# Expert and row numbers loaded eight at a time, deeper block buffers, and a wider spacing of the last unit's chain

### What does this kernel compute?

```python
x = layernorm(x + local_attention(x))     # x: 8 x 512 x 128, 16 heads of 8, window of 128 keys, causal
# second layer: a pre-norm block, then an outer norm
h = ln(x) * g1 + b1
x_resid = x + causal_attention(h)         # 16 heads, full causal over 512
xf = (ln(x_resid) * g2 + b2).reshape(4096, 128)
top_w, top_i = top_k(softmax(xf @ w_gate), 2); top_w /= top_w.sum(-1)
for e in range(8):                        # 8 experts, 128 -> 512 -> 128
    gate_e = where(top_i == e, top_w, 0).sum(-1)
    out += gate_e * (gelu(xf @ w1[e] + b1[e]) @ w2[e] + b2[e])
y = layernorm(x + out + x_resid)
```

### What was edited?

Experts (on VectorE and TensorE) and first rows (on SyncE) are no longer read one by one, where they are used, but eight in one load at the start of each group of eight blocks, into registers that are kept; VectorE loaded each expert twice before, in `copy_first` and in `finish`, and now once. The row buffers go from 8 to 12, the output buffers from 4 to 8. The first four copies of weights move from the start of the loop into the last unit, at its step 13. The places of the last unit's chain move apart, and its eight scatters go into eight turns in a row instead of every second one.

```diff
-X_DEPTH = 8
+X_DEPTH = 12
-Y_DEPTH = 4
+Y_DEPTH = 8
+AT_ONCE = 8
-CHAIN = {"values": (0, 1), "copy": 1, "turn": 3, "on": 4, "out": 5, "moments": 6, "variances": 7, "root": 8, "apply": 9, "xf": 10,
-         "logits": 11, "copy_rows": 12, "choose": 12, "gap": 13, "rank": 14, "place": 14, "weigh": 15, "plan": 16, "send": 17, "tails": 30}
-SEND_EVERY = 2
+CHAIN = {"values": (0, 1), "copy": 1, "turn": 3, "on": 5, "out": 7, "moments": 8, "variances": 10, "root": 11, "apply": 12, "xf": 14,
+         "logits": 16, "copy_rows": 17, "choose": 18, "gap": 20, "rank": 20, "place": 20, "weigh": 22, "plan": 24, "send": 24, "tails": 28}
+        def words(table_of, n, last, engine, largest):
+            return dict(zip(range(n, last), nc.values_load_multi_w_load_instructions(
+                table_of[0:1, n:last], engines=[engine], min_val=0, max_val=largest, skip_runtime_bounds_check_because=reason)[1]))
+        def group_end(n):
+            return min(n + AT_ONCE, EARLY_BLOCKS if n < EARLY_BLOCKS else BLOCKS)
+        def starts_group(n):
+            return (n if n < EARLY_BLOCKS else n - EARLY_BLOCKS) % AT_ONCE == 0
 # SyncE, load_block
-                first = nc.values_load(block_row[0:1, n:n + 1], engines=[mybir.EngineType.SP], min_val=0, max_val=TABLE_ROWS - BLK)
-                sp.dma_start(block_x[i], table[bass.ds(first, BLK), :]).then_inc(bx_in[i], 16)
+                if starts_group(n):
+                    first_rows.update(words(block_row, n, group_end(n), mybir.EngineType.SP, TABLE_ROWS - BLK))
+                sp.dma_start(block_x[i], table[bass.ds(first_rows[n], BLK), :]).then_inc(bx_in[i], 16)
 # GpSimd
-                j, between = divmod(n + Y_LAG + 1 - CHAIN["send"], SEND_EVERY)
-                if 0 <= j < CHOICES and between == 0:
-                    send(B - 1, j)
+                if 0 <= n + Y_LAG + 1 - CHAIN["send"] < CHOICES:
+                    send(B - 1, n + Y_LAG + 1 - CHAIN["send"])
 # VectorE
+            def copy_first(n):
+                if starts_group(n):
+                    expert_of.update(words(block_expert, n, group_end(n), mybir.EngineType.DVE, E - 1))
+                if n >= W_DEPTH:
+                    dve.wait_ge(hidden_ready, n - W_DEPTH + 1)
+                nc.vector.tensor_copy(block_w[n % W_DEPTH], pack[:, bass.ds(expert_of[n], 1), PACK_W1:FIRST]...).then_inc(w_ready, 1)
+                    if it == LAST and k == 13:
+                        dve.wait_ge(planned, 1)
+                        dve.wait_ge(moe_w, E * 16)
+                        dve.wait_ge(score_filled, BEFORE[LAST])
+                        for n in range(W_DEPTH):
+                            copy_first(n)
-            def expert_of(n):
-                return nc.values_load(block_expert[0:1, n:n + 1], engines=[mybir.EngineType.DVE], min_val=0, max_val=E - 1)
 # VectorE, finish
-                second_bias = pack[:, bass.ds(expert_of(n), 1), PACK_B2:PACK].rearrange("p e c -> p (e c)")
+                second_bias = pack[:, bass.ds(expert_of[n], 1), PACK_B2:PACK].rearrange("p e c -> p (e c)")
-                if m + 1 < BLOCKS:
+                if W_DEPTH <= m + 1 < BLOCKS:
                     copy_first(m + 1)
 # TensorE
-                if m >= Y_LAG:
-                    expert = nc.values_load(block_expert[0:1, m - Y_LAG:m - Y_LAG + 1], engines=[mybir.EngineType.PE], min_val=0, max_val=E - 1)
+                if m >= Y_LAG and starts_group(m - Y_LAG):
+                    expert_of.update(words(block_expert, m - Y_LAG, group_end(m - Y_LAG), mybir.EngineType.PE, E - 1))
```

More of the change, by code:

```diff
@@ L411, in build @@
         DVE_TILES = [range(share * TILES + 5, (share + 1) * TILES) for share in range(SHARES)]
+        def words(table_of, n, last, engine, largest):
+            reason = "the plan limits every block's expert and first row to these values"
+            return dict(zip(range(n, last), nc.values_load_multi_w_load_instructions(
[4 more added lines that the diff above has]
+            return (n if n < EARLY_BLOCKS else n - EARLY_BLOCKS) % AT_ONCE == 0
         block = ctx.enter_context(nc.Block())
@@ L499, in load_block @@
                     sp.wait_ge(y_out[i], n // X_DEPTH * 16)
-                first = nc.values_load(block_row[0:1, n:n + 1], engines=[mybir.EngineType.SP], min_val=0, max_val=TABLE_ROWS - BLK)
-                sp.dma_start(block_x[i], table[bass.ds(first, BLK), :]).then_inc(bx_in[i], 16)
+                if starts_group(n):
+                    first_rows.update(words(block_row, n, group_end(n), mybir.EngineType.SP, TABLE_ROWS - BLK))
+                sp.dma_start(block_x[i], table[bass.ds(first_rows[n], BLK), :]).then_inc(bx_in[i], 16)
+            first_rows = {}
             sp.wait_ge(moe_w, E * 16)
@@ L1163, in _ @@
             PARTS_OF_PLAN = 8
+            expert_of = {}
+            def copy_first(n):
[3 more added lines that the diff above has]
+                    dve.wait_ge(hidden_ready, n - W_DEPTH + 1)
+                nc.vector.tensor_copy(block_w[n % W_DEPTH], pack[:, bass.ds(expert_of[n], 1), PACK_W1:FIRST].rearrange("p e w -> p (e w)")
+                                      ).then_inc(w_ready, 1)
             for it in ITERATIONS:
@@ L1197, in _ @@
                         weigh(w)
-            dve.wait_ge(planned, 1)
-            dve.wait_ge(score_filled, BEFORE[LAST])
-            def expert_of(n):
-                return nc.values_load(block_expert[0:1, n:n + 1], engines=[mybir.EngineType.DVE], min_val=0, max_val=E - 1)
[L1205 to L1210, removed]
             def take_block(n):
@@ L1229, in finish @@
                                         ALU.mult).then_inc(block_done, 1)
-            copy_first(0)
             for m in range(BLOCKS + Y_LAG):
@@ L1598, in _ @@
                 if m >= Y_LAG:
-                    second_layer(m - Y_LAG, expert)
+                    second_layer(m - Y_LAG, expert_of[m - Y_LAG])
                 if m in CHAIN["values"]:
```

### Where does the old version spend its time?

How to read it: one execution, slowest core, us unless ns; L and a number is a source line. 1 busy time by engine, 2 the same in 40 slices (tenths; PEclk the granted TensorE clock), 3 DMA queues, 4 the chain that set the end, 5 groups by cost and what they waited for, 6 DMA issues and landing times.

```text
span 819.6 us, 21207 instructions
## 1 busy us (share of the span) xinstructions
PE 638.3 (78%) x7679; PEld 385.5 (47%) x7679; DVE 578.5 (71%) x1304; ACT 462.4 (56%) x757; POOL 426.5 (52%) x643
## 2 busy tenths in 40 slices
PE   3557988978887888788878888888878878999910
PEld 1323434434444444343434344444337768999900
DVE  1645667777676797979898889898736676566636
ACT  1125656656575565676676667666775545555503
POOL 4015556557466362424646464648666446555545
PEclk8559989999998899999999999999999999999965
DMA  5646436446436245352617161720111122322174
GB/s 172 154 85 149 137 81 151 134 92 143 136 69 135 89 84 144 65 147 41 178 36 185 28 186 27 187 59 24 45 41 48 42 61 83 86 67 61 51 180 133
DMA packets 64722, 82.27 MB, mean 100 GB/s; under 512 B 7672, under 2 KB 56288, under 8 KB 61548
## 3 DMA queue, kind: packets, MB, share of 16 engines
q1 hardware_dynamic: 60300, 72.45, 36.3%
q0 software_dynamic: 4320, 8.47, 3.1%
HBM read 43.55 MB, written 37.17 MB: 98 GB/s over the span
## 4 chain that ended last, share of the span: by engine, by line
PE 28%; DMA 25%; DVE 20%; issue 9%; SPq 7%; ACT 4%; POOL 4%; DVEq 2%; POOLq 0%; ACTq 0%
DMA parts_dram<-parts 10%; DMA arena<-parts_dram 9%; PE side_ps L1407 6%; SPq L449 4%; PE pair_ps L1556 4%; PE pair_ps L1428 4%; PE pair_ps L1568 3%; PE pair_ps L1327 3%; DVE row_max L887 2%; DVE row_max L885 2%; POOL rows_dram L631 2%; DMA rows_dram<-rows,row_at 2%; PE pair_ps L1387 2%; ACT probs L714 2%; DMA outputs_dram<-arena 2%
## 5 line engine op out<-in xcount | busy, mean ns | idle before, releaser
L714 ACT ACTIVATE probs<-pair_ps 128x1024 f32<-128x1024 f32 x272 | 275.4, 1022 | 118.1 <-PE pair_ps L1327 115.9
L1407 PE MATMUL side_ps<-probs,v_aug 128*32 128x256 f32 (+3 forms) x2048 | 164.3, 417 | 6.6 <-POOL probs L619 2.3
L606 POOL TENSOR_SCALAR_AFFINE_SELECT probs<-probs 128x512 f32<-128x512 f32 x96 | 61.2, 637 | 135.2 <-ACT probs L714 134.1
L1327 PE MATMUL pair_ps<-arena 50*128 50x256 bf16 (+3 forms) x1024 | 107.8, 287 | 24.8 <-DVE rest L908 5.6
L840 ACT ACTIVATE arena<-pair_ps,arena 128x128 f32<-128x128 f32 x284 | 81.2, 369 | 73.8 <-PE pair_ps L1556 72.1
L876 DVE TENSOR_REDUCE row_max<-pair_ps 128x4 f32<-128x768 f32 x96 | 89.7, 953 | 40.4 <-PE pair_ps L1361 39.9
L672 POOL DMA_INDIRECT outputs_dram<-arena x71 | 72.8, 1025 | 72.8 <-DVE arena L1228 64.5
L885 DVE TENSOR_REDUCE row_max<-pair_ps 128x2 f32<-128x1024 f32 x64 | 77.2, 1219 | 15.5 <-PE pair_ps L1387 15.1
L1556 PE MATMUL pair_ps<-arena 128*128 128x128 f32 x568 | 77.4, 280 | 8.2 <-issue 6.7
L1327 PEld LDWEIGHTS pair_ps<-arena 50*128 50x128 bf16 x1024 | 32.8, 95 | 107.4 <-issue 43.4
L1407 PEld LDWEIGHTS side_ps<-probs,v_aug 128*32 128x32 f32 x2048 | 48.1, 110 | 62.0 <-issue 38.8
(11 more groups left out here) (177 smaller groups left out, 1048.3 us busy)
## 6 DMA issues: line engine op xcount, KB each, us to landing
arena<-parts_dram SPq DMA_DIRECT2D x96, 192.0 KB
parts_dram<-parts SPq DMA_DIRECT2D x32, 384.0 KB, 3.1
parts_dram<-parts SPq DMA_DIRECT2D x32, 256.0 KB
pack<-in_pack SPq DMA_DIRECT2D x8, 578.0 KB, 7.4
arena<-rows_dram SPq DMA_DIRECT2D x71, 65.0 KB, 1.9
parts_dram<-parts SPq DMA_DIRECT2D x32, 128.0 KB
arena<-parts_dram SPq DMA_DIRECT2D x32, 128.0 KB
x_t<-in_x_t SPq DMA_DIRECT2D x8, 256.0 KB, 6.7
```

The lines of the kernel that those rows point to most:

```text
L714: nc.scalar.activation(probs[:, n % PROBS, :], pair_ps[RING_AT["score", n][0]][:, :, :].rearrange("p b t -> p (b t)"), ACT.Exp, scale=SCAL ...
L1327: last = nc.tensor.matmul(pair[:, r, col:col + width], k_st[u % STACKS][own, gs, j * P:(j + 1) * P], q_st[u % STACKS][own, gs, q0:q0 + wid ...
L1407: last = nc.tensor.matmul(o_ps[c * VHEAD:(c + 1) * VHEAD, q0:q0 + width], v_aug[u % 2][:, j, first:first + VHEAD], probs[:, slot, r * T + ...
```

### What were the times without the change?

| | before |
|---|---|
| median of 3 runs | 825.49 us (822.29 to 828.37) |
| the profiled execution | 821.32 us, span 819.6 us |
| busy: PE, DVE, ACT, POOL | 78%, 71%, 56%, 52% of the span |
| blocks' loop | from about 616 to 781 us |
| DVE busy, 700 to 780 us | 50.20 of 80 us |
| PE busy, 700 to 780 us | 76.56 of 80 us |

### Did it help?

The kernel now needs 2.8% less time.

The changed kernel took 801.41 us (median of 10 runs, 793.68 to 806.86) against 822.7 us for the one before (10 runs, 819.93 to 828.37). The ratio is 0.9723, with a 95% interval of 0.9685 to 0.9762, so some 23 us are gained (20 to 26) where 14 were forecast. The ratio and its interval leave out the slow runs, those more than 1.5% above the fastest of the same kernel, and so say a little more than the 21.3 us between the medians.

What follows compares the result with a forecast made beforehand. TensorE's 1.9 us a block was taken as the floor of the 71-block loop, 141 of its 165 us. Gains of 9 + 4 + 2 + 1 = 16 us at best, counted as 14, gave 811 us, range 801 to 819.

Steps and rivals of the forecast that it cites:

- the term for the buffers: Waits for block rows in the block loop, 4.5 us in ten waits: 12 row and 8 output buffers should take 2 us.
- VectorE's register loads set the step in the loop: Loop over 71 blocks: most of some 24 us lost is VectorE's, 0.7 to 1.1 us a block for loads and what follows.
- Most of it is 0.15 us on each of some 60 blocks: Block loop: VectorE's 2.05 us a block gives way to TensorE's 1.9, 0.15 us on some 60 blocks, 9 us.
- One load for eight is what lightens VectorE: Block loop: one load for eight blocks lowers VectorE to about 1.4 us of work a block, so TensorE's 1.9 decides.
- The chain's spacing gives back time: Blocks carrying the last unit's chain: spreading its parts, with the cheaper loads, gives back 4 of TensorE's 5.7 us in gaps.
- The early copies save 1 us: Before the first block: four early weight copies save 1 us, and cost VectorE 1.7 us in the last unit.
- The rival: Loads of block 41 on wait for the later chain and GpSimd's sends; 20 us stall gives 831; slower by over 1%: 0.05.
- A grouped load has a price of its own: Block loop: a reason, with late blocks' rows placed later, for counting 14 us instead of 16; no size of its own.

### Why was the prediction right in direction and too small?

Forecast were 14 us less; the kernel went from 822.7 to 801.4 us, ratio 0.9723 (0.9685 to 0.9762), 20 to 26 us less. The main cause is the bounds checks that came with every register load: the change's new loads go without them. In the changed kernel with the old single loads put back the time was 811.8 us (ratio 0.9892), and with the same loads but no checks 799.7 us (0.9723), the whole gain. The second cause is the row buffers, 12 instead of 8. With 8 row and 4 output buffers put back the time was 809.4 us (0.9885), with the 4 output buffers alone 801.9. Added to the kernel before, the new loads gave a ratio of 0.9899, the 12 row buffers 0.9958, both together 0.9784 (0.9711 to 0.9857).

The step that failed is the term for the buffers: the prediction put it at 2 us, and the runs show 4 to 8 us in the loop over the 71 blocks. It also took 2 us off its sum of 16, and the loop and the approach to it gained 21.4 instead.

- **"VectorE's register loads set the step in the loop": right, and right in sum.** The prediction counted 9 us from the blocks' step and 4 us where the last unit's chain is woven in, 13 in all. With the loads alone changed, the traced loop was 12.7 us shorter (160.4 to 147.7 us), and with the loads alone put back 12.7 us longer (140.4 to 153.1).
- **"Most of it is 0.15 us on each of some 60 blocks": wrong place.** With the loads alone changed, 11.4 us came in the first 25 blocks, where VectorE also carries the chain of the last unit (66.4 to 55.0 us), and 1.5 us in the other 45. Among the later blocks VectorE's undisturbed turn was 1.97 us against TensorE's 1.90: 0.07, not 0.15. In the first 25 blocks a step averaged 66.4 / 25 = 2.66 us. TensorE's waits there were 11.8 us over all lines, of which the prediction took the 5.7 of one line, and TensorE was busy 5.1 us longer than in the changed kernel, in part because its granted clock fell to 0.64 for 4 us.
- **"One load for eight is what lightens VectorE": wrong.** With one unchecked load a block the kernel took 801.1 us, and with two unchecked single loads a block on VectorE 799.7; with the same two loads checked, 811.8. The diff had `skip_runtime_bounds_check_because` in it, and the prediction did not price it. A checked load is followed by two more instructions on VectorE's queue, 0.19 + 0.02 us, twice a block. With checks VectorE stood idle for 16.6 us ahead of its weight copies and 22.5 us ahead of its bias additions; without them for 1.9 and 0.2. That the sum of 13 us came true all the same is in part luck.
- **"Deeper buffers take 2 us of the row waits": the term that failed.** It was read off the 4.5 us of waits for rows in the kernel before. The 12 row buffers shortened the loop by 3.7 us alone, by 4.0 beside the new loads (147.7 to 143.7) and by 8.2 in the changed kernel with 4 output buffers (151.2 to 143.0). In the runs' ratios they are 0.4%, 1.2% and 1.2%, or 3, 9 and 10 us, with 4, 7 and 5 us of uncertainty. They are worth most in the changed kernel. The reason that its traces give, and no run tests by itself, is that the change makes the buffer's round trip longer. In one stall with 8 buffers the trip took 10.6 us: 4.4 until GpSimd, busy with the last unit's rows in eight successive turns, came to the scatter, and 1.8 for SyncE's load of eight first rows. At its shortest it takes 5.3 us, and 8 buffers leave 1.6 us for delays. That stall of 2.1 us was followed by a block of 3.42 us instead of 1.78, since the granted clock had fallen (0.63 over those 4 us). A stall can cost more than its entry in the list of waits.
- **"The chain's spacing gives back time": not shown.** With the chain and the scatters where they had been, the changed kernel took 799.7 us, ratio 0.9732 against 0.9723. In the traces the new places take away one wait of 2.0 us for the last unit's rows, and the loop is 1.0 us shorter.
- **"The early copies save 1 us": about that.** The first block was taken 4.7 us after the last gate matmul before the loop instead of 6.1. No run puts the copies back alone.
- **The rival, a stall ahead of the late blocks because the chain ends later and GpSimd sends eight row groups in a row: the delay came, the stall did not.** GpSimd's scatters of blocks 24 to 31 started 4 to 6.5 us after VectorE had finished them, where 0.8 us is usual. The 12 row buffers covered it: in the changed kernel the transpose never waited for rows, and its two waits in the loop come to 0.6 us.
- **"A grouped load has a price of its own": the traces show it, the medians do not.** The loop is 140.4 us with eight at a time and 137.1 with one bare load a block, all of the difference after block 25, where each load of eight held VectorE's queue for about 2 us; the medians are 801.4 and 801.1. With 8 row buffers it would also be paid on SyncE, where the load of eight sits in the buffer's round trip.

The loads changed alone gave between 5 and 12 us by the clock of the runs, and 12.7 in the loop of the one traced, which was the shortest of five. In the traced loops the parts are 12.7 us for the loads, 4.0 for the row buffers beside them and 3.3 for all the rest; by the runs, whose single parts are known to 4 to 7 us, the split cannot be told more finely than "about half each".

### What carries over to other kernels?

A register load's bounds check is work on the queue of the engine that loads, and where that engine is within some per cent of the pace it is worth removing before anything is grouped; it shows as idle time with no releaser ahead of the instruction that uses the register, and by name in the list of the load line's instructions. A list of waits is no measure of what a deeper buffer is worth once the change also moves work on the queues in the buffer's round trip: add up the trip with the delays that those queues will have, and compare it with the number of buffers times the step. Where a change has several parts, add each alone and take each away alone: the row buffers were 4 us of the loop one way and 8 the other, and the traces show other parts of the change, the rows sent in a row and the load of eight, lengthening the trip that the buffers cover.

### What did the runs show of the hardware?

A load of eight registers holds an engine's queue in one piece, and its time depends on more than the count. The ten loads on SyncE and on VectorE in the changed kernel (eight of eight registers, one of six, one of a single one; ns least/median/most):

```profile
L416 SPq TENSOR_LOAD <-rest x10: 279/1214/1897, 606.8 to 739.5; - x10
L416 DVEq TENSOR_LOAD <-rest x10: 311/770/2097, 609.8 to 749.3; - x10
```

On VectorE and TensorE the five loads for blocks 0 to 39 took 0.59 to 0.86 us each and the three of eight from block 41 on 1.95 to 2.10; on SyncE it was the other way round, 1.67 to 1.90 and then 0.53 to 0.64. A single register took 0.28 to 0.32 us. The kernel suggests why: in their tile the experts start at a word number divisible by eight and the first rows 71 words later, so that the short loads all start at such a number (0, 8, ... for the experts; 71 + 41 = 112 for the rows) and the long ones do not. The grouped loads of all six traces that have them fit this, but no run moved the words in the tile, so the cause is not shown.

VectorE's copy of the weights where a late group begins:

```profile
702.93 0.43 DVE L1186 COPY arena<-pack 128x516 f32 x1 [1.67 <-ACT arena L854]
```

The load of eight ahead of it starts at 700.8 us and takes 2.00 us, and VectorE is idle for 1.67 us; the releaser named, ScalarE, is only the last semaphore to come before. Such a gap is 1.2 to 1.8 us at the four late groups and at most 0.6 at the early ones; in the kernel with one unchecked load a block no gap ahead of a copy is over 0.5 us. The Trainium skill, "Runtime: NRT & Kernel Launch", section "Instruction fetch mechanics", gives about 200 ns for each register that a load fills, even in bulk, for loads from HBM; eight of them would be 1.6 us, an estimate from that figure. The long loads of this trace come near it with 1.67 to 2.10 us, the short ones of 0.53 to 0.86 us do not; the table here is a tile in SBUF, not in HBM.

TensorE's granted clock fell after a short stall in the middle of a dense stretch, but not after every one. In the kernel before, a wait of 2.5 us for the last unit's normed rows was followed by this (columns as above):

```profile
636.00:640.00 4.00, 1.48 (x14) 1.29 (x13) 3.91 (x9) 1.14 (x4) 3.11 (x3) 1.00 0.12 34
640.00:644.00 4.00, 3.86 (x23) 3.66 (x21) 1.25 (x4) 1.92 (x5) 1.02 (x2) 0.64 0.22 65
```

PE was busy for 1.48 of 4 us, and in the next 4 us the granted clock was 0.64 of full speed, the mean of time at 2.4 GHz and at the lower level of 1.2 GHz, with 23 matmuls instead of the 38 that a full stretch holds. In the changed kernel with the old buffer depths a wait of 2.45 us did not have this effect:

```profile
628.00:632.00 4.00, 1.60 (x14) 1.61 (x15) 1.78 (x8) 0.57 (x3) 1.65 (x2) 1.00 0.38 110
632.00:636.00 4.00, 4.00 (x38) 4.00 (x37) 3.25 (x14) 2.50 (x11) 0.97 (x1) 1.00 0.12 35
```

In the loop of the changed kernel every stretch reads 1.00.
